# An attention and feed-forward layer on one core: a new order of merge, masks, weighing and turning, and a first head group moved from SBUF to SBUF

**Trace summary.** How to read it: one execution, slowest core, us unless ns; L and a number is a source line. 1 busy time by engine, 2 the same in 40 slices (tenths; PEclk the granted TensorE clock), 3 DMA queues, 4 the chain that set the end, 5 groups by cost and what they waited for, 6 DMA issues and landing times.

```text
span 1381.0 us, 21077 instructions
## 1 busy us (share of the span) xinstructions
PE 1310.3 (95%) x7332; PEld 1029.6 (75%) x7332; DVE 678.7 (49%) x1359; ACT 610.1 (44%) x1772; POOL 401.1 (29%) x459
## 2 busy tenths in 40 slices
PE   5767999999999999999999998999999999999997
PEld 3435667777777777777777777888888888888886
DVE  3766755765765765765765753412323223233222
ACT  1754644644643543553554642433333333333321
POOL 1653674452452452352352330400101011011000
PEclk7767999999999999999999999999999999999999
DMA  6773499587587588578579648562122121121110
GB/s 175 225 188 66 138 300 315 183 254 243 184 237 259 183 229 275 183 212 290 177 207 326 208 162 289 199 242 85 41 67 69 39 70 47 61 69 44 41 32 16
DMA packets 89882, 228.82 MB, mean 166 GB/s; under 512 B 11056, under 2 KB 19888, under 8 KB 89648
## 3 DMA queue, kind: packets, MB, share of 16 engines
q1 hardware_dynamic: 89776, 227.47, 52.6%
HBM read 156.12 MB, written 62.91 MB: 159 GB/s over the span
## 4 chain that ended last, share of the span: by engine, by line
PE 87%; DVE 4%; issue 2%; ACT 2%; DMA 2%; POOL 2%; SPq 1%; DVEq 0%; ACTq 0%; POOLq 0%
PE bank L686 36%; PE bank L760 25%; PE bank L746 7%; PE bank L610 5%; PE bank L596 4%; PE bank L623 3%; PE bank L522 3%; PE bank L542 2%; PE bank L531 1%; ACT prob L817 1%; DMA qk_d<-rope_q 1%; PE bank L580 1%; PE bank L693 1%; DVE head_lo L1014 0%; DVE merged_s L984 0%
## 5 line engine op out<-in xcount | busy, mean ns | idle before, releaser
L1269 POOL TENSOR_TENSOR prob<-prob,inv 128x512 f32<-128x512 f32 x128 | 133.1, 1041 | 286.8 <-DVE inv L1008 286.8
L686 PE MATMUL bank<-h_hi,ring_hi 128*128 128x512 f32 x512 | 206.9, 404 | 2.2 <-POOL ring_lo L1242 2.2
L760 PE MATMUL bank<-h_hi,wh_hi 128*128 128x512 f32 (+1 forms) x520 | 201.4, 387 | 0.0
L760 PE MATMUL bank<-h_lo,wh_hi 128*128 128x512 f32 (+1 forms) x520 | 201.3, 387 | 0.0
L760 PE MATMUL bank<-h_hi,wh_lo 128*128 128x512 f32 (+1 forms) x520 | 200.6, 386 | 0.0
L686 PE MATMUL bank<-h_lo,ring_hi 128*128 128x512 f32 x512 | 200.6, 392 | 0.0
L686 PE MATMUL bank<-h_hi,ring_lo 128*128 128x512 f32 x512 | 200.3, 391 | 0.0
L817 ACT ACTIVATE prob<-merged_s,low 128x128 f32<-128x128 f32 x512 | 198.7, 399 | 2.5 <-DVE low L988 2.5
L1192 DVE TENSOR_TENSOR h_lo<-h_s,h_hi 128x512 fp32r<-128x512 f32 x63 | 43.7, 693 | 287.5 <-ACT h_hi L943 287.5
L998 DVE COPY_PREDICATED probT<-lower_s,bank 128x512 f32<-128x512 uint8 x128 | 93.9, 733 | 152.6 <-PE bank L610 152.6
L939 ACT ACTIVATE h_s<-bank,sh_s 128x512 f32<-128x512 f32 x63 | 43.5, 690 | 275.7 <-PE bank L760 275.7
(11 more groups left out here) (116 smaller groups left out, 2543.5 us busy)
## 6 DMA issues: line engine op xcount, KB each, us to landing
ring_hi<-w_hi_d SPq DMA_DIRECT2D x84, 512.0 KB, 5.0
ring_lo<-w_lo_d SPq DMA_DIRECT2D x84, 512.0 KB, 6.1
qk_s<-qk_d SPq DMA_DIRECT2D x128, 192.0 KB, 5.0
qk_d<-qk_hi SPq DMA_DIRECT2D x32, 512.0 KB, 6.2
h_d<-h_s SPq DMA_DIRECT2D x64, 256.0 KB, 5.5
h_in<-h_d SPq DMA_DIRECT2D x64, 256.0 KB, 2.8
qk_d<-rope_q SPq DMA_DIRECT2D x32, 256.0 KB, 5.9
ring_raw<-in_wffn SPq DMA_DIRECT2D x12, 512.0 KB, 7.6
```

What stands on the lines that cost most here:

```text
L686: mm = pe.matmul(acc[:, :], w, a, start=(first and n == 0), stop=(last and n == 2))
L760: mm = pe.matmul(acc[:, tok], w, a, start=(k == 0 and n == 0), stop=(k == KH - 1 and n == 2))
L1269: pool.tensor_tensor(p[:], p[:], inv[T % 2][:].unsqueeze(2).broadcast_to([P, GH, P]), ALU.mult).then_inc(prob_ready, 1)
```

**Timings so far.**

- measured time, median of three: 1386.71 us
- the profiled execution's own time: 1382.75 us
- its span: 1381.0 us
- TensorE (PE) busy: 1310.3 us, 95%
- VectorE (DVE) busy: 678.7 us, 49%
- ScalarE (ACT) busy: 610.1 us, 44%
- GpSimd (POOL) busy: 401.1 us, 29%
- granted TensorE clock, mean: 0.971

**Task.**

```python
qkv = x @ Wqkv
q, k, v = split(qkv, 3)                 # 16 heads of 16
q, k = rope(q), rope(k)
scores = einsum('bhqd,bhkd->bhqk', q, k) / sqrt(16)
scores = where((dist <= 0) & (dist >= -127), scores, -inf)
out = einsum('bhqk,bhkd->bhqd', softmax(scores), v)
x = layernorm(x + out @ Wout)
h = silu(x @ w1.T * s1) * (x @ w2.T * s2)   # 1024 wide
h = gelu(h @ h1.T * sh1)
h = gelu(h @ h2.T * sh2)
out = layernorm(x + h @ w3.T * s3)
```

**Modification.** On VectorE the merge of a step goes ahead of the masks of step T-3, and on TensorE the weighing of step T-4 goes ahead of the turning of step T-3. Both halves of the output projection stand at step 21 (before: 20 and 21), both turns of the normalised x at step 23 (before: 22 and 23), and the residuals, norms and splits that follow them are moved to match. The first projection of the next block's q and k and the second of its v come a step earlier, the split of its x a step later, with the wait for that split put ahead of v. At the start ScalarE makes the high part of x (before: VectorE), and the first head group of q and k goes straight from SBUF to SBUF in 24 transfers, half of them issued by SyncE and half by ScalarE; the stores to DRAM, for the second head group, follow them.

```diff
-QK_A = (7 - 16, 13 - 16)
+QK_A = (6 - 16, 13 - 16)
 QK_B = (8 - 16, 14 - 16)
-V_STEP = (3 - 16, 5 - 16)
+V_STEP = (3 - 16, 4 - 16)
 HEAD_STEP = (7, 11, 15, 19)
-PROJ_STEP = (20, 21)
-TURN_STEP = (22, 23)
+PROJ_STEP = (21, 21)
+TURN_STEP = (23, 23)
 LOAD_X = 10
-SPLIT_X = 16 - 32
+SPLIT_X = 17 - 32
 QK_LOAD = (13 - 16, 13 - 16, 3, 4)
...
-EARLY = (("P", 1), ("N", 1))
+EARLY = (("P", 0), ("N", 0))
 LAG_NORM, LAG_TURN, LAG_WEIGH = 2, 3, 4
...
+        def qk_count(g):
+
+            return 64 * (g // NQK + 1) + (20 * 16 if g % NQK == 0 else 0)
+
+        def first_group_high(eng, r):
+
+            for j in range(2):
+                at = HALF * (r + 2 * j)
+                lo = SLOT * r
+                q, k = qk_hi[at:at + HALF].bitcast(F32), qk_hi[64 + at:64 + at + HALF].bitcast(F32)
+                eng.dma_start(qk_s[0][lo:lo + 16, 0, j].bitcast(F32), q).then_inc(qk_in[0], 16)
+                eng.dma_start(qk_s[0][lo + 16:lo + 32, 0, j].bitcast(F32), q).then_inc(qk_in[0], 16)
+                eng.dma_start(qk_s[0][lo:lo + 16, 1, j].bitcast(F32), k).then_inc(qk_in[0], 16)
+                eng.dma_start(qk_s[0][lo + 32:lo + 48, 1, j].bitcast(F32), k).then_inc(qk_in[0], 16)
+
+        def first_group_low(eng, r):
+
+            for j in range(2):
+                at = HALF * (r + 2 * j)
+                lo = SLOT * r
+                eng.dma_start(qk_s[0][lo + 32:lo + 48, 0, j].bitcast(F32), rope_q[at:at + HALF]).then_inc(qk_in[0], 16)
+                eng.dma_start(qk_s[0][lo + 16:lo + 32, 1, j].bitcast(F32),
+                              rope_q[64 + at:64 + at + HALF]).then_inc(qk_in[0], 16)
+
         block = ctx.enter_context(nc.Block())
...
                     for g in range(4 * (b - 1) + 2 * hf, 4 * (b - 1) + 2 * hf + 2):
-                        sp.wait_ge(qk_in[g % NQK], 64 * (g // NQK + 1))
+                        sp.wait_ge(qk_in[g % NQK], qk_count(g))
                 for rows, parts in ((slice(0, 64), slice(0, 2)), (slice(64, 128), slice(0, 3, 2))):
...
+            sp.wait_ge(qk_high, 1)
+            first_group_high(sp, 0)
+            sp.wait_ge(qk_low, 1)
+            first_group_low(sp, 0)
             store_high(0, 0)
             store_low(0, 0)
-            load_qk(0, 0)
             sp.wait_ge(first_done, 6)
...
                         load_qk(b, hg)
-                b = att_block(T, SPLIT_X - 1)
+                b = att_block(T, SPLIT_X - 2)
                 if b is not None and b >= 2:
...
                 elif kind == "V":
+                    pe.wait_ge(xT_ready, b + 1)
                     for kc in range(KD):
...
                 if i == 0:
-                    pe.wait_ge(qk_in[g % NQK], 64 * (g // NQK + 1))
+                    pe.wait_ge(qk_in[g % NQK], qk_count(g))
                 k0 = max(i - 1, 0) * P
...
                     scores(T)
+                if LAG_WEIGH <= T < STEPS * NB + LAG_WEIGH:
+                    weigh_behind(T - LAG_WEIGH)
                 if LAG_TURN <= T < STEPS * NB + LAG_TURN:
                     prob_transpose(T - LAG_TURN)
-                if LAG_WEIGH <= T < STEPS * NB + LAG_WEIGH:
-                    weigh_behind(T - LAG_WEIGH)
                 for use in misc_uses(T, True):
...
             act.activation(wq_hi[:, 0], wq_f[:, 0], ACT.Copy).then_inc(wattn_hi, 1)
+            act.wait_ge(xT_in, 16)
+            act.activation(xT_hi[:], xT_raw[:], ACT.Copy).then_inc(xT_hi_ready, 1)
             act.wait_ge(wattn_in[1], 16)
...
             qk_top(0, 0)
+            act.wait_ge(qk_high, 1)
+            first_group_high(act, 1)
+            act.wait_ge(qk_low, 1)
+            first_group_low(act, 1)
             for pair in range(2):
...
                 b = ffn_block(T, f)
+                a = att_block(T, TURN_STEP[1] + 1)
+                if a is not None:
+                    bx_top(a, 1)
+                if T < STEPS * NB and T % NT:
+                    copy_scores(T)
                 for n in range(2):
...
                         stage_v(a, n, ps_misc)
-                a = att_block(T, TURN_STEP[0] + 1)
-                if a is not None:
-                    bx_top(a, 0)
-                if T < STEPS * NB and T % NT:
-                    copy_scores(T)
                 if 1 <= T < STEPS * NB + 1:
...
                         h0_top(b, m)
-                a = att_block(T, TURN_STEP[1])
+                a = att_block(T, TURN_STEP[0])
                 if a is not None:
-                    bx_top(a, 1)
+                    bx_top(a, 0)
                 for hg in range(NG):
...
-            x_top(0)
             dve.wait_ge(wattn_hi, 1)
...
                     rope_second(ps_first["B", 1])
+                a = att_block(T, PROJ_STEP[1] + 1)
+                if a is not None:
+                    residual(a, 1)
+                a = att_block(T, TURN_STEP[1] + 1)
+                if a is not None:
+                    bx_low(a, 1)
+                if T < STEPS * NB:
+                    merge(T)
+                if LAG_TURN <= T < STEPS * NB + LAG_TURN:
+                    masks(T - LAG_TURN)
+                a = att_block(T, PROJ_STEP[0])
+                if a is not None:
+                    residual(a, 0)
                 a = att_block(T, PROJ_STEP[0] + 1)
                 if a is not None:
-                    residual(a, 0)
-                a = att_block(T, TURN_STEP[0] + 1)
+                    normed(x_s, meanvar, 0, a, rstd_ready, x1_ready)
+                a = att_block(T, TURN_STEP[0])
                 if a is not None:
                     bx_low(a, 0)
-                if LAG_TURN <= T < STEPS * NB + LAG_TURN:
-                    masks(T - LAG_TURN)
-                if T < STEPS * NB:
-                    merge(T)
-                a = att_block(T, PROJ_STEP[1])
-                if a is not None:
-                    residual(a, 1)
-                    normed(x_s, meanvar, 0, a, rstd_ready, x1_ready)
-                a = att_block(T, PROJ_STEP[1] + 1)
-                if a is not None:
-                    normed(x_s, meanvar, 1, a, rstd_ready, x1_ready)
-                a = att_block(T, TURN_STEP[1])
-                if a is not None:
-                    bx_low(a, 1)
                 for hg in range(NG):
...
                         swish(b, m)
+                a = att_block(T, PROJ_STEP[1] + 1)
+                if a is not None:
+                    normed(x_s, meanvar, 1, a, rstd_ready, x1_ready)
                 if T == 1:
...
                     rotate(0, 1)
-                a = att_block(T, PROJ_STEP[0] + 1)
+                a = att_block(T, PROJ_STEP[0])
                 if a is not None:
...
```

**After the run.** Run time went down by 0.87%.

The kernel after took 1375.43 us (median of five runs, 1370.50 to 1378.64) against 1386.71 us before. The ratio is 0.9913, with a 95% interval of 0.9886 to 0.9940, so 11.3 us came off. The profiled execution took 1373.19 us.

What follows compares the result with a forecast made beforehand. It took TensorE as the limit from about 243 us and waits for the first head group and the merge as the limit in the first 24 steps; gains of 5, 6 and 1 to 2 us less 1 to 2 gave 1375 us (1363 to 1386).

Steps and rivals of the forecast that it cites:

- nearly all of it ahead of step 24: Whole kernel: the gain of 11 to 12 us was expected nearly all in the first 140 us.
- 5 us kept from the direct move of the first head group: Kernel start: first scores at about 25 us, 6 us earlier, of which 5 us were kept.
- The price of an issue: Kernel start: 0.43 to 0.69 us for each move issued, so the twelve on each queue end near 23 us.
- the landing of some 2 us: Kernel start: the small moves land in some 2 us, an estimate below the 5 us of the larger moves.
- only the second head group was thought to suffer: Kernel start: stores behind the issues land near 33 us; the second group's loads come near 39.5, its scores ready near 38.
- 6 us from the merge ahead of the masks: First 24 steps: copies into the transposed weights leave the scores loop; half of 12.9 us of merge waits, 6 us, comes back.
- Nothing reordered there can give back more than a few microseconds: From about 243 us: TensorE is the limit, busy 443.95 of 447 us, so reordering gives a few microseconds at most.
- 1 to 2 us for the split of x on ScalarE and a step later: The x split, moved to ScalarE and a step later: a gain of 1 to 2 us.
- 1 to 2 us off for the turns at step 23: Step 23, directly ahead of the feed-forward's first piece: both turns of normalised x cost 1 to 2 us over eight blocks.
- The prediction's rival to the other side: Step 24: late x1 split costs 1.5 to 2 us in each of eight blocks; 1391 us; chance of slower 0.09.

**Why the time came out as forecast, and by other sums.**

**The main cause.** The kernel got 11.3 us faster because the merge now goes ahead of the masks on VectorE, while the weighing goes ahead of the turning on TensorE. With these two orders alone on the kernel before, the time was 1373.21 us, a ratio of 0.9909, as much as the whole change (0.9913). With the masks put first again in the kernel after, it went up to 1382.19 us. Neither order does it alone: the merge's place alone gave 0.9983, the weighing's alone 0.9999. Where the gain falls depends on the new places of projection and turning. The two orders alone gain 1.8 us by step 24 and 9.6 us behind it; in the kernel after, with the new places, the first 24 steps end 10.65 us earlier and the rest loses 1.1 us. The kernel after with only the turning put first again was not run.

**The total, right, partly by luck.** The prediction said 1375 us, faster, nearly all of it ahead of step 24. The measured time is 1375.43 us. In the traces 10.65 us are gained ahead of step 24, and the rest of the span gives 1.1 us of them back, which leaves 9.6. The place of the gain was right; the terms of the sum were mostly off, and their errors cancelled.

**5 us kept from the direct move of the first head group: wrong.** The move kept nothing. Alone on the kernel before it measured 1386.02 us, a ratio of 1.0000; with it undone, the kernel after took 1371.57 us. Two steps of the reasoning failed. The price of an issue was taken as 0.43 to 0.69 us, but SyncE's twelve issues start every 0.73 us and end at 25.28 us, and ScalarE's at 25.57, not near 23; the landing of some 2 us was right (2.1 us to the first scores). And only the second head group was thought to suffer from the stores standing behind the issues. In fact the next rotation on VectorE, which writes the tile that the stores of the low part read, waits for them until 34.5 us, with the merge of step 1 behind it in program order. So step 0 starts 3.8 us earlier and step 4 0.8 us later. With tiles of its own for the second half of q and k, so that its rotation waits for no store of the first, that wait was gone (1369.32 us), but ahead of step 3 one for the load of the next x, from the same queue, held VectorE until 36.40 us.

**6 us from the merge ahead of the masks: the mechanism right, the size off.** The masks did stand in the loop from scores to scores: in the kernel before, VectorE waited 10.6 us for the turned weights between 60 and 126 us, with the merge behind. Alone, the new order brought step 24 forward by 2.9 us; undone in the kernel after, it cost 11.65 us there (6.8 us of the median time). That the price depends on what else holds the loop fits the waits: with the two orders alone, and projection and turning at their old places, four waits around these still hold TensorE for 8.5 us in the last stretch before step 24.

**"Nothing reordered there can give back more than a few microseconds", of the stretch where TensorE is busy: wrong.** The engine was read as full at 443.95 of 447 us, but a step still gets shorter when the shape of the array's tiles changes once less. The weighing next to the scores saves one such change in each step with weighing: from the scores to the feed-forward the changes of product took 0.684 us before and 0.509 with the weighing first. With the two orders alone, 16 steps (one block's worth) take 103.25 us instead of 105.26, through the six and a half blocks from step 24 on. The prediction gave this reorder no term at all. In the kernel after half of it is lost again to the new places (104.28 us).

**1 to 2 us for the split of x on ScalarE and a step later, 1 to 2 us off for the turns at step 23: right in direction at most, and the second too small.** The later split alone brought step 24 forward by 2.1 us, no more than executions of the same code differ by; 0.3 us were left at step 56, and the time did not move (a ratio of 0.9994). With ScalarE making the high part of x, the first rotation starts at 11.45 us instead of 11.66. The new places cost 1.0 us in each filled block, through six and a half blocks, not 1 to 2 us in all. Against that they bring step 24 forward by 9.0 us when the two orders are there (with the x split moved as well). With the old places kept from the second block on, the kernel took 1366.93 us. The prediction's rival to the other side, a wait of 1.5 to 2 us in each block for the split of the turned x, did come, but measured 3.8 us in seven times.

**What was not foreseen.** In the kernel after steps 104 to 120 take 106.33 us against 102.19, and ScalarE waits up to 9.07 us there for a load of the second half's weights, with the scores' copies behind it. With the splits of these weights two steps later the kernel took 1366.94 us and these steps 99.66 us. Why the loads come later is not shown: with the two orders alone the steps ahead are shorter still, and steps 104 to 120 take 102.10 us.

**Left open.** From step 24 to 56 the kernel after loses 1.3 us where 16 steps are 1.0 us shorter further on. In this stretch the DMA share reaches 0.98, and its length differed from kernel to kernel (216.8 us in the kernel after, 213.7 with the direct move undone, 213.1 with the second tiles, 215.5 before), also between kernels with the same code there. No run took it apart.

**What to carry to other kernels.**

A busy TensorE is not a full one: count how often the shape of its tiles changes in a step, and put products of one shape side by side. In a loop through two in-order engines, what stands ahead of the loop's own instruction belongs to the loop; two orders that each gain nothing alone can pay together, so try them together. Before a head start is counted, ask what else waits behind the same queue: here a store, and under it a load, ate all of it.

**What the runs showed of the hardware.**

One change of the array's tile shape less saved 0.175 us in each step with weighing, where a turn followed by a feed-forward product of the same shape left 0.028 us between starts.

Moves of 16 partitions by 2 KB from SBUF to SBUF took SyncE 0.68 to 0.89 us each to issue, while the load of x took 0.43 us in the kernel before and 0.79 us behind the stores in the kernel after; from the end of the last issue, ScalarE's at 25.57 us, to the first scores (27.65 us) it was 2.1 us.

Where ScalarE's 9.07 us wait made TensorE idle, its granted clock fell to 0.68 over 10 us, so products of the next step ran slower too: four scores took 1.04 us at 753.23 us and 0.50 us at 745.52 us.
